# Turning P through two PSUM banks, the causal mask on VectorE, and other places for the load and use of Wo

**Profiler page.** One profiled execution on the slowest core, in us unless ns is written; L12 is line 12 of the kernel. 1 busy time (PEld: TensorE's weight loads), 2 busy tenths in 40 slices (PEclk: granted clock), 3 DMA queues, 4 the chain that ended last, 5 costly groups with the idle time before them and its releaser, 6 DMA issues.

```text
span 2338.1 us, 40002 instructions; the slowest of 8 cores (2329.4 to 2338.1 us)
## 1 busy us (share of the span) xinstructions
PE 2254.5 (96%) x15040; PEld 1366.7 (58%) x15040; DVE 959.1 (41%) x2066; ACT 624.8 (27%) x1014; POOL 237.9 (10%) x448
## 2 busy tenths in 40 slices
PE   4999999999999999999999889999999899999997
PEld 3888888865666666666666544444444544444443
DVE  0000000007767767767667733222225523333334
ACT  0000000006666665666666630000002300000003
POOL 1000000000000000100000101111110111111110
PEclk8999999999999999999999999999999999999998
DMA  9999999522232222332222229666663455555568
GB/s 159 166 170 170 168 171 168 94 34 42 38 52 40 37 37 37 46 47 37 37 37 37 37 42 193 118 116 117 117 116 54 67 81 83 79 79 83 84 87 290
DMA packets 78088, 214.49 MB, mean 92 GB/s; under 512 B 8784, under 2 KB 11984, under 8 KB 71376
## 3 DMA queue, kind: packets, MB, share of 16 engines
q0 software_dynamic: 63936, 174.19, 48.8%
q1 hardware_dynamic: 13968, 37.76, 5.2%
HBM read 369.30 MB, written 16.78 MB: 165 GB/s over the span
## 4 chain that ended last, share of the span: by engine, by line
PE 93%; DMA 3%; DVE 1%; issue 1%; ACT 1%; POOL 0%; DVEq 0%; ACTq 0%; POOLq 0%
PE P L387 37%; PE P L350 19%; PE P L332 9%; PE P L335 9%; PE P L460 6%; PE P L481 5%; PE P L500 5%; DMA arena<-xs 2%; PE P L505 1%; DMA arena<-wo 1%; PE P L438 1%; PE P L396 1%; PE P L423 1%; DMA arena<-wt 0%; DVE arena L798 0%
## 5 line engine op out<-in xcount | busy, mean ns | idle before, releaser
L387 PE MATMUL P<-arena 128*128 128x512 bf16 x4096 | 910.1, 381 | 13.6 <-DMA arena<-wo 8.8
L387 PEld LDWEIGHTS P<-arena 128*128 128x128 bf16 x4096 | 400.0, 98 | 494.1 <-issue 24.9
L350 PE MATMUL P<-arena 128*128 128x512 bf16 x2048 | 500.0, 379 | 0.7 <-DVE arena L698 0.7
L618 ACT ACTIVATE arena<-arena 128x256 bf16<-128x256 f32 (+7 forms) x256 | 321.7, 1257 | 236.0 <-PE P L460 132.8
L350 PEld LDWEIGHTS P<-arena 128*128 128x128 bf16 x2048 | 200.3, 98 | 204.6 <-issue 0.9
L805 DVE TENSOR_TENSOR arena<-P,arena 128x512 f32<-128x512 f32 x128 | 88.4, 691 | 525.2 <-PE P L396 275.1
L332 PE MATMUL P<-arena 128*128 128x256 bf16 x1984 | 223.3, 274 | 5.9 <-DMA arena<-xs 5.9
L335 PE MATMUL P<-arena 128*128 128x256 bf16 x1984 | 221.7, 273 | 0.0
L460 PEld LDWEIGHTS P<-arena 128*128 128x128 bf16 x2304 | 157.6, 98 | 106.7 <-issue 34.8
L698 DVE CAST arena<-P 128x256 bf16<-128x256 f32 x64 | 27.2, 425 | 462.9 <-PE P L335 414.5
L332 PEld LDWEIGHTS P<-arena 128*128 128x128 bf16 x1984 | 194.9, 98 | 29.3 <-issue 6.1
(11 more groups left out here) (54 smaller groups left out, 1182.7 us busy)
## 6 DMA issues: line engine op xcount, KB each, us to landing
arena<-xs POOLq DMA_DIRECT2D x31, 2048.0 KB, 47.5
arena<-wq POOLq DMA_DIRECT2D x128, 256.0 KB, 6.0
arena<-wt POOLq DMA_DIRECT2D x128, 256.0 KB, 4.5
arena<-wo POOLq DMA_DIRECT2D x120, 256.0 KB, 3.9
arena<-xo SPq DMA_DIRECT2D x64, 256.0 KB, 8.0
out<-arena SPq DMA_DIRECT2D x16, 1024.0 KB, 8.7
arena<-wkv POOLq DMA_DIRECT2D x4, 1024.0 KB, 22.8
arena<-xs POOLq DMA_DIRECT2D x4, 512.0 KB, 25.7
```

Of the source, the lines that this page charges most:

```text
L350: mm = t.matmul(out, wq[h % 2][:, kc * 128:(kc + 1) * 128], xm[:, 2 * hf:2 * hf + 2, kc, :], start=(kc == 0), stop=(kc == DC - 1))
L387: mm = t.matmul(bank[j], ctx[:, kc, i * 128:(i + 1) * 128], w, start=(kc == 0), stop=last)
L618: sc.activation(dst[:, 0:n], src[:, 0:n], AF.Exp, bias=mx[:, col:col + 1], scale=-1.0, accum_out=ls[:, col:col + 1]).then_inc(S["a_exp"], 1)
```

**Timings so far.**

| what | value |
|---|---|
| median of the runs | 2340.48 us |
| the profiled execution, its own time | 2340.12 us |
| its span on the slowest core | 2338.1 us |
| TensorE busy in the span | 2254.5 us (96%) |
| VectorE busy, ScalarE busy | 959.1 us (41%), 624.8 us (27%) |
| mean granted TensorE clock of the cores | 0.988 to 0.990 |
| chain that ended last, share of TensorE | 93% |
| TensorE's mask matmuls (L505) from 500 to 1250 us | 59.4 us busy, 218 of them, 273 ns each |
| starts of VectorE's first score piece (L714) in three of the last steps | 1321.10, 1332.27, 1343.09 us |

**Reference program.**

```python
# attention: x (4, 2048, 4096), 32 heads of 128, 8 groups of K and V
q = (x @ Wq); kv = (x @ Wkv)              # split into heads and groups
s = where(causal, -inf, q @ k.T) / sqrt(128)
ctx = softmax(s) @ v
x = layernorm(x + ctx @ Wo + bo)
# feed-forward: one matrix and 8 low-rank pairs, averaged
h = einsum('bsd,nrd->nbsr', x, lora_A)
x = layernorm(x + x @ W.T + bias + einsum('nbsr,nor->bso', h, lora_B * coef))
```

**Modification.** The transposes of P alternate between two banks (the second half of `P[2]` and of `P[3]`) up to step 58, and use one bank after it. The Q products from the sixth on use one bank. The causal mask is no longer added by a matmul with the identity on TensorE: VectorE adds it to the scores in PSUM ahead of the scaling. Groups 3 and 5 of the transposes are copied by ScalarE, so that VectorE copies group 4 alone. The Q matmuls are spread anew over the pieces of a step, and the last of them fall into step 59. The ring's offsets are reordered so that its first three slots lie in space that is free early, and these three units are fetched after the scores of step 59. The last block of Wo is worked tile by tile in its last 18 chunks, not 22, and the low-rank product waits for its four weight units one by one.

```diff
-OFF_RING = (65536, 67584, 69632, 71680, 204800, 206848, 208896, 210944, 212992, 215040, 225056)
+OFF_RING = (225056, 212992, 215040, 65536, 67584, 69632, 71680, 204800, 206848, 208896, 210944)
...
-SIDE_WO = DC - 2 * NR
+SIDE_WO = DC - 2 * NR + 4
...
+        def q_bank(n):
+            return n % 2 if n < 5 else 0
...
-        TURN = P[3][:, 512:1024].bitcast(BF16)
+        TURN = [P[i][:, 512:1024].bitcast(BF16) for i in (2, 3)]
+        ONE_BANK = 58
+        def turn_bank(d, g):
+            return TURN[g % 2 if d < ONE_BANK else 1]
...
-            g.wait_ge(S["t_pv"], 128)
             for u in range(NE, UNITS):
+                if u == NE:
+                    g.wait_ge(S["t_s"], 6 * 60)
+                if u == NE + 3:
+                    g.wait_ge(S["t_pv"], 128)
...
+                    elif n < 5:
+                        t.wait_ge(S["a_q"], n - 1)
                     else:
-                        t.wait_ge(S["a_q"], n - 1)
+                        t.wait_ge(S["a_q"], n)
...
             def lora(hf, s):
                 if s == 0:
-                    if hf == 0:
-                        for u in range(4):
-                            unit_here(LAT0 + u)
...
                 for kc in range(DC):
+                    if hf == 0 and s == 0 and kc % 8 == 0:
+                        unit_here(LAT0 + kc // 8)
...
             def turned(d, g):
...
-                if g == 0 and d >= 1:
-                    t.wait_ge(S["v_pt"], 3 * d)
-                elif 1 <= g <= 3:
-                    t.wait_ge(S["a_p"], 3 * d + g)
-                elif g >= 4:
-                    t.wait_ge(S["v_pt"], 3 * d + g - 3)
+                if d < ONE_BANK and g == 0:
+                    t.wait_ge(S["v_pt"], d)
+                elif d < ONE_BANK:
+                    t.wait_ge(S["a_p"], 5 * d + g - 1)
+                elif g == 5:
+                    t.wait_ge(S["v_pt"], d + 1)
+                else:
+                    t.wait_ge(S["a_p"], 5 * d + g)
...
-                if c % 3 != 0:
-                    if n == 1:
-                        t.wait_ge(S["mask"], 16)
-                    mm = t.matmul(s_ps(n)[:, nk - 256:nk], mask[:, 256:384], mask[:, 0:256], start=False, stop=True)
...
-                    if d < 59:
-                        some(q, (4, 4, 6, 6, 4, 8)[c])
+                    if d < 59 and c >= 3:
+                        some(q, (8, 6, 8)[c - 3])
+                    elif 1 <= d <= 59 and c < 2:
+                        some(q, 5)
...
# ScalarE, in each step
                 if d >= 2:
                     ctx_out(d - 2, True)
+                if 1 <= d <= 59:
+                    q_out(4 + d)
...
+                if d >= 1:
+                    turned_out(d - 1, 3)
                 exp_row(d, 2)
+                if d >= 1:
+                    turned_out(d - 1, 5)
                 exp_row(d, 3)
-                if d < 59:
-                    q_out(5 + d)
...
# VectorE
+            def masked(d, c):
+                nk = pieces(d)[c][3]
+                last = s_ps(6 * d + c)[:, nk - 256:nk]
+                v.wait_ge(S["t_s"], 6 * d + c + 1)
+                v.tensor_tensor(last, last, mask[:, 0:256], ALU.add).then_inc(S["v_m"], 1)
...
             for d in range(64):
                 shifted(d, 0)
                 if d >= 1:
                     inverse(d - 1, 2)
+                masked(d, 1)
+                if d >= 1:
+                    normed(d - 1, 2)
                 shifted(d, 1)
                 if d >= 1:
-                    normed(d - 1, 2)
                     inverse(d - 1, 3)
-                shifted(d, 2)
+                masked(d, 2)
                 if d >= 1:
                     normed(d - 1, 3)
+                shifted(d, 2)
                 inverse(d, 0)
                 shifted(d, 3)
+                masked(d, 4)
                 normed(d, 0)
-                if d >= 1:
-                    turned_out(d - 1, 3)
                 shifted(d, 4)
                 inverse(d, 1)
+                masked(d, 5)
                 if d >= 1:
                     turned_out(d - 1, 4)
                 shifted(d, 5)
                 normed(d, 1)
-                if d >= 1:
-                    turned_out(d - 1, 5)
```

More of the change, by code:

```diff
@@ L180, in build_nc @@
                "a_kv", "a_q", "a_exp", "a_p", "a_ctx", "a_h", "a_sd", "a_y", "a_t",
-               "v_ini", "v_kv", "v_s", "v_l", "v_p", "v_pt", "v_n", "v_x", "v_r", "v_bn", "v_mv", "v_rs", "v_nm", "v_y", "v_t"]
+               "v_ini", "v_kv", "v_m", "v_s", "v_l", "v_p", "v_pt", "v_n", "v_x", "v_r", "v_bn", "v_mv", "v_rs", "v_nm", "v_y", "v_t"]
         )
@@ L189, in s_ps @@
             return P[n % 2]
+        def q_bank(n):
+            return n % 2 if n < 5 else 0
         def q_ps(n):
-            return P[2][:, (n % 2) * 512:(n % 2) * 512 + 512]
+            return P[2][:, q_bank(n) * 512:q_bank(n) * 512 + 512]
         bank = [P[i][:, 512 * u:512 * u + 512] for i in (2, 0, 1, 3) for u in range(2)]
@@ L367, in wide @@
                 if kc == 0:
-                    if gb == 0 and j < 2:
+                    if gb == 0 and j == 0:
                         t.wait_ge(S["a_q"], 64)
+                    elif gb == 0 and j == 1:
+                        t.wait_ge(S["v_pt"], ONE_BANK)
                     elif gb == 0 and j < 6:
@@ L451, in turned @@
                 p = p_small[cls // 2] if cls % 2 == 0 else p_big[cls // 2]
+                if d == 0 and g == 0:
+                    t.wait_ge(S["mask"], 16)
                 t.wait_ge(S["v_p"], 4 * d + cls + 1)
-                if g == 0 and d >= 1:
-                    t.wait_ge(S["v_pt"], 3 * d)
-                elif 1 <= g <= 3:
-                    t.wait_ge(S["a_p"], 3 * d + g)
-                elif g >= 4:
-                    t.wait_ge(S["v_pt"], 3 * d + g - 3)
+                if d == 0 and g == 0:
+                    t.wait_ge(S["a_q"], 4)
+                if d < ONE_BANK and g == 0:
[6 more added lines that the diff above has]
+                    t.wait_ge(S["a_p"], 5 * d + g)
                 for k in range(nk):
-                    mm = t.transpose(TURN[:, k * 128:(k + 1) * 128], p[:, (k0 + k) * 128:(k0 + k + 1) * 128],
+                    mm = t.transpose(turn_bank(d, g)[:, k * 128:(k + 1) * 128], p[:, (k0 + k) * 128:(k0 + k + 1) * 128],
                                      mask[:, 256:384])
@@ L469, in pv @@
                     tile, out, pt = ss, PV_SMALL, pt_small[d % 2]
-                    t.wait_ge(S["a_p"], 3 * d + 1)
-                    t.wait_ge(S["v_pt"], 3 * d + 1)
+                    t.wait_ge(S["a_p"], 5 * d + 4)
                     if d >= 1:
@@ L476, in pv @@
                     tile, out, pt = sb, PV_BIG, pt_big[d % 2]
-                    t.wait_ge(S["a_p"], 3 * d + 3)
-                    t.wait_ge(S["v_pt"], 3 * d + 3)
+                    t.wait_ge(S["a_p"], 5 * d + 5)
+                    t.wait_ge(S["v_pt"], d + 1)
                     t.wait_ge(S["a_ctx"], 2 * d + 1)
@@ L498, in scores @@
                     w1 = min(nk, w0 + 512)
-                    masked = c % 3 != 0 and w1 == nk
                     mm = t.matmul(s_ps(n)[:, w0:w1], qb[p % 2][hh][:, tile * 128:(tile + 1) * 128],
-                                  kv[:, g // 4, g % 4, 0, k0 + w0:k0 + w1], start=True, stop=not masked)
-                if c % 3 != 0:
-                    if n == 1:
-                        t.wait_ge(S["mask"], 16)
-                    mm = t.matmul(s_ps(n)[:, nk - 256:nk], mask[:, 256:384], mask[:, 0:256], start=False, stop=True)
+                                  kv[:, g // 4, g % 4, 0, k0 + w0:k0 + w1], start=True, stop=True)
                 mm.then_inc(S["t_s"], 1)
@@ L603, in turned_out @@
                 dst = pt[:, k0 * 256:(k0 + nk) * 256].rearrange("p (k u c) -> p k u c", u=2, c=128)[:, :, cls // 2, :]
-                sc.copy(dst, TURN[:, 0:nk * 128].rearrange("p (k c) -> p k c", c=128)).then_inc(S["a_p"], 1)
+                sc.copy(dst, turn_bank(d, g)[:, 0:nk * 128].rearrange("p (k c) -> p k c", c=128)).then_inc(S["a_p"], 1)
             def exp_row(d, cls):
@@ L644, in act_program @@
             ctx_out(62, False)
+            turned_out(63, 3)
+            turned_out(63, 5)
             ctx_out(63, True)
@@ L704, in shifted @@
                 col = (d % 2) * 4 + cls
-                v.wait_ge(S["t_s"], n + 1)
+                if c % 3 == 0:
+                    v.wait_ge(S["t_s"], n + 1)
+                else:
+                    v.wait_ge(S["v_m"], 4 * d + (1, 2, 0, 3, 4)[c - 1])
                 if cls == 0 and d >= 1:
@@ L747, in turned_out @@
                 dst = pt[:, k0 * 256:(k0 + nk) * 256].rearrange("p (k u c) -> p k u c", u=2, c=128)[:, :, cls // 2, :]
-                v.tensor_copy(dst, TURN[:, 0:nk * 128].rearrange("p (k c) -> p k c", c=128)).then_inc(S["v_pt"], 1)
+                v.tensor_copy(dst, turn_bank(d, g)[:, 0:nk * 128].rearrange("p (k c) -> p k c", c=128)).then_inc(S["v_pt"], 1)
+            v.wait_ge(S["mask"], 16)
```

(3 more changed lines are left out.)

**Forecast.** The prediction took TensorE as the limit in attention steps with Q products. Mask 26 us, early ring fetch 5 and low-rank product 4, less 7 lost in first and last steps, gave 28 us less: 2312 us, range 2300 to 2334.

**Effect.** The kernel now needs 1.4% less time.

The changed kernel takes 2308.74 us (median), the kernel before 2340.48 us: ratio 0.986, 95% interval 0.984 to 0.9879, so 1.4% faster. In some executions one die of the chip ran at a lower clock, which makes them longer whatever the kernel; the ratios leave these out, and where a run's median is one of them its other times are given.

What follows compares the result with a forecast made beforehand.

Steps and rivals of the forecast that it cites:

- TensorE's matmuls bound the steps: Attention steps with Q products: TensorE is the limit; dropping four mask matmuls saves 0.43 us a step, 26 us over 59 steps.
- the two banks take waits away: Attention steps: two banks for the transposes take waits away; no size was given.
- VectorE and ScalarE have room: Steps with Q products: VectorE rises to about 10.1 us, ScalarE to about 9.9, both under TensorE's 12.9 us.
- Its other leg: Attention steps: VectorE gives up two copies of some 0.5 us; ScalarE takes them for some 0.7 us each.
- The first steps lose 2 us: First attention step: it has fewer Q matmuls between its scores and loses 2 us.
- The last steps lose 5 us: Steps without Q products, some 11 us each, not bound by TensorE: 1 us lost a step for five steps.
- the longer chain of mask and copy alike: Steps without Q products: the longer chain of mask, scaling, exponential and copy shows, at 1 us a step.
- The early fetch of three ring units gains 5 us: Fetching three ring units during the last steps removes TensorE's wait of 4.94 us for Wo.
- The low-rank product gains 4 us, as two of its weight units come free earlier: Low-rank product, which waited 5.20 us: two of four weight slots come free a stretch earlier, about 4 us gained.
- the forecast's 28: Whole kernel: predicted saving of 28 us, from 26 + 5 + 4 - 7.

**Why the prediction was right, and where its steps were off.**

The forecast was 2312 us in a range of 2300 to 2334, and 2308.74 us came out. The main cause is the one it named: in the attention steps that have Q products TensorE is busy all the time, so a step lasts as long as its matmuls, and the change takes four mask matmuls of 0.11 us out of each. With the mask alone put back on TensorE, the changed kernel takes 2334.72 us, 24 to 26 us more; 26 us had been forecast. But in every arrangement that was run the gain needs the second bank of the transposes. With the mask moved to VectorE and nothing else changed but the order of VectorE's list, the kernel takes 2371.03 us, 1.2% more than before; with all of the change but the second bank it takes 2389.93 us.

Point by point:

- **TensorE's matmuls bound the steps.** Right. The step went from 13.37 to 12.83 us, 0.54 us. The mask is 0.44 of it (13.26 us with the mask back on TensorE). The other 0.10 us or so were small waits, by the distances between starts some 0.06 us a step ahead of the transposes and 0.05 ahead of the products of P and V; the forecast said that the two banks take waits away and counted nothing for it. They went with the second bank and the new spread of Q, which no run separates.
- **VectorE and ScalarE have room.** Right as to load: 9.85 and 9.68 us a step were measured (460.73 and 452.74 of 600 us, times 12.83), with 10.1 and 9.9 forecast. The one bank left for the Q products brought no wait either: TensorE is busy for 600.00 of 600 us. But load was not the question. With the mask moved alone VectorE is busy 77%, as in the changed kernel, and TensorE loses some 1.0 us a step, since VectorE's list comes late to one copy and the next transposes need the bank of that copy. The forecast named the two banks as something that takes waits away; they are worth more, as in the runs made the mask's gain turns into a loss without them. Its other leg, two copies handed to ScalarE, is not needed: with these copies back on VectorE and the second bank kept, the step is 12.83 us all the same, with VectorE busy 82%. Whether another order of VectorE's list or another spread of Q could do with one bank wasn't tried.
- **The first steps lose 2 us.** Wrong, small: the first two steps got shorter, from 21.14 to 19.66 us.
- **The last steps lose 5 us.** Too small a term. Steps 58 to 62 went from 58.42 to 65.03 us, and from the start of step 63 to the start of Wo behind the last product with V it went from 31.77 to 36.18 us: 11.0 us in all. The forecast blamed the longer chain of mask and copy alike. With the two copies back on VectorE both stretches together take 59.97 + 33.89 = 93.86 us against 101.21, so ScalarE's copies behind its exponentials account for 7.3 of the 11.0 us. With the mask back on TensorE the two stretches take 99.07 us, 2.1 us less; that is little more than the spread, as two runs with the same attention steps as the changed kernel took 99.83 and 100.58 us. What the rest belongs to is open.
- **The early fetch of three ring units gains 5 us.** Right: with the fetch put back behind the attention the kernel takes 2314.4 us, some 5 us more when each is set against the kernel before that ran beside it, and TensorE waits 4.9 us for Wo again.
- **The low-rank product gains 4 us, as two of its weight units come free earlier.** Right in size, and in reason only in part. From the last transposes ahead of it to the start of W it took 29.39 us and now takes 22.48, 6.9 us less; 3.7 us of that are given back ahead of it, where the tiles of the last Wo block follow each other faster than VectorE and ScalarE deliver the rows. With the last 22 chunks of Wo tile by tile, as before, and all else of the change kept, all four units are fetched late again and seven of the eight cores wait for them, but for less than before: from the end of the transposes to the end of its first 32 matmuls the product takes 5.1 us (median of the cores) against 10.0 before and 3.5 in the changed kernel. So the early units are the smaller part; the larger comes most likely from waiting for the units one by one, which the forecast left out and no run takes away alone.

On core 7 the sum closes: start of the first step 0.45 us earlier, the first two steps 1.5, steps 2 to 57 30.3 (748.58 to 718.29 us), last steps 11.0 the other way, from there to the row transposes 3.4, the low-rank product 6.9, the rest 0.6 the other way: 30.9 us, as the spans show (2337.9 to 2307.0). That the forecast's 28 came out so near is in part luck, since terms that were off stood on either side: steps 2 to 57 gave some 4 us more, the first two 3.5, and the last steps cost 6 us more.

**What to carry to other kernels.**

Before work is moved from a saturated engine to one with room, look at which buffers the freed engine then waits for: that the other engine is busy only 77% of the time says nothing when the next matmuls need the very bank that the other engine's ordered list will empty later. Here a second bank was worth more than a lighter engine: the two copies that left VectorE gave nothing as long as both banks were there. And a split of copies that is harmless where the matrix engine is the limit must be looked at again in the steps where it is not: there a short copy behind a long exponential goes straight into the time.

**What the runs showed of the hardware that was not expected.**

The waits of the last steps cost more than their length, since TensorE's granted clock falls behind them. The changed kernel, windows and timeline:

```profile
1338.00:1348.00 10.00, 6.54 (x40) 3.78 (x39) 5.34 (x16) 6.59 (x11) 0.00 (x0) 0.68 0.01 2
```

```profile
1340.22 0.61 PE L486 MATMUL P<-arena 128*128 128x128 bf16 x8 [1.57 <-ACT arena L627]
1341.84 0.58 PE L486 MATMUL P<-arena 128*128 128x128 bf16 x4 [1.01 <-DVE arena L787]
1343.30 1.01 PE L486 MATMUL P<-arena 128*128 128x128 bf16 x8 [0.88 <-ACT arena L627]
...
1345.38 3.42 PE L406 MATMUL P<-arena 128*128 128x512 bf16 x8
...
1349.09 1.89 PE L406 MATMUL P<-arena 128*128 128x512 bf16 x8
```

After three waits of 1.57, 1.01 and 0.88 us with few matmuls between them, eight matmuls took 3.42 us at the lower of the two levels (1.2 GHz), and eight of the same kind took 1.89 us a little later at 2.4 GHz. From 1280 to 1370 us the mean granted clock was 0.98 on core 7 before and 0.92 after. The Trainium skill, "TensorE: Matmul & The Clock Gate", section "A second HAM failure mode: psum-queue depth-cycling", tells of a kernel that cycles through PSUM banks and whose small idle times between groups of matmuls make the clock fall and rise; the trace agrees, with 3.42 against 1.89 us.
